# The first chunk prepared in all eight PSUM banks, and the last chunk finished in pieces

## What was changed

The preparation of the first chunk places its tiles over all eight banks. All four Z tiles are projected ahead of the rank-128 projection, and the four matmuls ahead of softplus follow each other. In the last two chunks the carry copies are left out. Of the last chunk's last state GpSimd multiplies two row blocks and VectorE the other two, one by one. The last chunk's gate, transposes, projection, result, residual and store then go tile by tile (128 tokens each), the transposed tile in the bank that the sum had held, and the projection of tile i in bank 4 + i. The new semaphores are left out here.

```diff
...
 JOBS = ("X0", "X1", "X2", "X3", "G0", "G1", "DT", "DL0", "DL1", "DL2", "DL3", "YF0", "YF1", "YF2", "YF3", "BC", "OUT0",
         "OUT1", "BT", "DUT0", "DUT1", "DUT2", "DUT3", "Z0", "Z1", "Z2", "Z3", "XN0", "XN1")
 CLAIMS = sorted(JOBS, key=lambda name: CLAIMED[name])
-FIRST_CLAIMS = ("X0", "X1", "X2", "X3", "Z0", "Z1", "DT", "Z2", "DL0", "Z3", "DL1", "DL2", "DL3", "BC", "BT", "DUT0",
-                "DUT1", "DUT2", "DUT3", "XN0", "XN1")
+FIRST_CLAIMS = {"X0": 0, "X1": 1, "X2": 2, "X3": 3, "Z0": 6, "Z1": 7, "Z2": 4, "Z3": 5, "DT": 0, "DL0": 1, "DL1": 2,
+                "DL2": 3, "DL3": 0, "BC": 6, "BT": 7, "DUT0": 1, "DUT1": 2, "DUT2": 3, "DUT3": 0, "XN0": 6, "XN1": 7}
 
 FIRST_TURN, BANK_A, BANK_B = -2, 6, 7
 
 
 def claims_of(turn):
     if turn < 0:
-        return FIRST_CLAIMS if turn == -1 else ("XN0", "XN1")
-    needs = {"G": turn < CHUNKS, "Y": turn >= 1, "O": turn >= 1, "XN": turn < CHUNKS - 2}
+        return tuple(FIRST_CLAIMS) if turn == -1 else ("XN0", "XN1")
+    needs = {"G": turn < CHUNKS, "Y": 1 <= turn < CHUNKS, "O": 1 <= turn < CHUNKS, "XN": turn < CHUNKS - 2}
     return [name for name in CLAIMS if needs.get(name.rstrip("0123"), needs.get(name[0], turn < CHUNKS - 1))]
 
 
 PLACE = {}
-count = [0, 0]
+count = [0] * 8
 for turn in range(FIRST_TURN, CHUNKS + 1):
     for name in claims_of(turn):
-        k = BANK_OF[name]
-        PLACE[turn, name] = (BANK_A, BANK_B)[k], count[k]
-        count[k] += 1
+        number = FIRST_CLAIMS[name] if turn < 0 else (BANK_A, BANK_B)[BANK_OF[name]]
+        PLACE[turn, name] = number, count[number]
+        count[number] += 1
 
 
 def build(nc, a, out):
...
         xn2_in = sem("xn2_in")
         x1_in = sem("x1_in")
         scan_set = sem("scan_set")
-        full = {BANK_A: sem("full_a"), BANK_B: sem("full_b")}
-        freed = {BANK_A: sem("freed_a"), BANK_B: sem("freed_b")}
+        full = [sem(f"full{i}") for i in range(8)]
+        freed = [sem(f"freed{i}") for i in range(8)]
         x_padded = sem("x_padded")
         tap_ready = sem("tap_ready")
         conv_step = sem("conv_step")
...
                         store_c(q + 1)
             store_chunk(CHUNKS - 2)
             load_x1(CHUNKS - 1)
-            store_chunk(CHUNKS - 1)
-            sp.wait_ge(stored, 16 * CHUNKS)
+            for i in range(TPC):
+                at = tiles_of(CHUNKS - 1).start + i
+                sp.wait_ge(tile_done, i + 1)
+                sp.dma_start(out[:, at:at + 1, :], g_out[(CHUNKS - 1) % B][:, i:i + 1, :]).then_inc(stored, 16)
+            sp.wait_ge(stored, 16 * (CHUNKS - 1 + TPC))
 
 
 
...
 
             for d in range(DB):
                 make_du(-1, d)
+            def last_state(h):
+                for d in range(DB // 2):
+                    pool.wait_ge(scan_done, unit(CHUNKS - 1, DB * (DS - 1) + d + 1))
+                    pool.wait_ge(c_loaded[1], 64 * CHUNKS)
+                    pool.tensor_tensor(h[:, d, :], h[:, d, :], c_bc[:, STATE_BUFS - 1, :], ALU.mult).then_inc(part_pool, 1)
+
             for q in range(CHUNKS):
                 for n in range(DS):
                     g = DS * q + n
                     h = hst[n % STATE_BUFS]
+                    if g == CHUNKS * DS - 1:
+                        last_state(h)
+                        break
                     pool.wait_ge(scan_done, unit(q, DB * n + DB))
-                    pool.tensor_copy(carry1[q % B][:, n, :], h[:, :, CH - 1]).then_inc(carry_done, 1)
+                    if q < CHUNKS - B:
+                        pool.tensor_copy(carry1[q % B][:, n, :], h[:, :, CH - 1]).then_inc(carry_done, 1)
                     pool.wait_ge(c_loaded[n // 2 % 2], 64 * q + 16 * (n // 4 + 1))
-                    pool.wait_ge(carry_done, g + 1)
+                    if q < CHUNKS - B:
+                        pool.wait_ge(carry_done, g + 1)
                     c = c_bc[:, n % STATE_BUFS, :].unsqueeze(1).broadcast_to([P, DB, CH])
                     pool.tensor_tensor(h[:], h[:], c, ALU.mult).then_inc(hc_ready, 1)
                     for d in range(DB):
...
                         spread_du(q, n + SPREAD_LEAD)
                     if q >= 1 and n in POOL_RES:
                         residual(q - 1, POOL_RES.index(n))
-            for h in range(2):
-                residual(CHUNKS - 1, h)
+            for i in range(TPC):
+                o_st = g_out[(CHUNKS - 1) % B][:, i, :]
+                pool.wait_ge(tile_gated, i + 1)
+                pool.wait_ge(x1_in, 16 * CHUNKS)
+                pool.tensor_tensor(o_st, o_st, x1[:, i, :], ALU.add).then_inc(tile_done, 1)
 
 
 
...
                     elif q + 1 < CHUNKS:
                         spread_du(q + 1, u + AHEAD - UNITS)
                     slot(q, u)
-            for d in range(DB):
-                turn_y(CHUNKS, d)
+            for i in range(TPC):
+                act.wait_ge(tile_turned, i + 1)
+                act.copy(y_fin[:, :, i * P:(i + 1) * P],
+                         bank[i][:].rearrange("p (d t) -> p d t", t=P)).then_inc(tile_copied, 1)
 
 
 
...
             for d in range(DB):
                 for part in range(KC - 1):
                     conv(-1, d, part)
-            for i in range(2):
+            for i in range(TPC):
                 z_part(-1, i)
             dt_rows(-1)
-            z_part(-1, 2)
             make_delta(-1, 0)
-            z_part(-1, 3)
-            for d in range(1, DB):
+            bc(-1)
+            make_delta(-1, 1)
+            turn_b(-1)
+            for d in range(2, DB):
                 make_delta(-1, d)
-            bc(-1)
-            turn_b(-1)
             for k in range(KB):
                 turn_xn2(-1, k)
             for q in range(CHUNKS):
...
                     v.tensor_tensor_scan(h[:, d, :], dA[:, at % DA_BUFS, :], bank[4 + u % 2][:],
                                          carry1[q % B][:, n, d:d + 1], ALU.mult, ALU.add).then_inc(scan_done, 1)
                     slot(q, u)
+            last = hst[(DS - 1) % STATE_BUFS]
+            for d in range(DB // 2, DB):
+                v.wait_ge(scan_done, unit(CHUNKS - 1, DB * (DS - 1) + d + 1))
+                v.wait_ge(c_loaded[1], 64 * CHUNKS)
+                v.tensor_tensor(last[:, d, :], last[:, d, :], c_bc[:, STATE_BUFS - 1, :], ALU.mult).then_inc(part_dve, 1)
+
+            def tile_result(i):
+                g = g_out[(CHUNKS - 1) % B][:, i, :]
+                v.wait_ge(tile_out, i + 1)
+                wait_freed(v, CHUNKS - 1, "G1")
+                v.tensor_tensor(g, bank[TPC + i][:, 0:D], g, ALU.mult).then_inc(tile_gated, 1)
+
             for i in range(TPC):
-                gate_y(CHUNKS - 1, i)
-            for h in range(2):
-                result(CHUNKS, h)
+                v.wait_ge(y_tile, i + 1)
+                v.wait_ge(z_ready, CHUNKS)
+                z = zy[(CHUNKS - 1) % B][:, i, :]
+                v.tensor_tensor(z, bank[i][:], z, ALU.mult).then_inc(y_gated, 1)
+                if i >= 2:
+                    tile_result(i - 2)
+            for i in range(2, TPC):
+                tile_result(i)
 
 
 
...
             for d in range(DB):
                 for k in range(KB):
                     x_half(-1, d, k)
-            for i in range(2):
+            for i in range(TPC):
                 for k in range(KB):
                     z_part(-1, i, k)
             for d in range(DB):
                 low_rank(-1, "DT", 0, DR, d)
-            for k in range(KB):
-                z_part(-1, 2, k)
-            dt(-1, 0)
-            for k in range(KB):
-                z_part(-1, 3, k)
-            for d in range(1, DB):
+            for d in range(DB):
                 dt(-1, d)
             for d in range(DB):
                 low_rank(-1, "BC", DR, 2 * DS, d)
...
                 turn_du(-1, d)
             for k in range(KB):
                 turn_xn2(-1, k)
+            for i in range(2):
+                wait_freed(pe, -1, f"Z{2 + i}")
+            for d in range(DB):
+                wait_freed(pe, -1, f"DUT{d}")
             spread(0, 0)
             for q in range(CHUNKS):
                 for u in range(UNITS):
...
                         if q >= back:
                             add_up(q - back, n, d)
                     slot(q, u)
-            for n in range(DS - 3, DS):
+            for n in range(DS - 3, DS - 1):
                 for d in range(DB):
                     add_up(CHUNKS - 1, n, d)
+
+            def add_last(d, i):
+                last = hst[(DS - 1) % STATE_BUFS]
+                return pe.matmul(bank[i][:, d * P:(d + 1) * P], last[:, d, i * P:(i + 1) * P], ident[:],
+                                 is_transpose=True, start=False, stop=(d == DB - 1))
+
             for d in range(DB):
-                turn_y(CHUNKS, d)
-            for h in range(2):
-                for part in range(TPC):
-                    out_proj(CHUNKS, h, part)
+                if d < DB // 2:
+                    pe.wait_ge(part_pool, d + 1)
+                else:
```

(36 more changed lines are left out.)

## The program it belongs to

```python
xn = _layernorm(x)
x_, z = split(W_in @ xn)                      # 512 + 512 rows
xc = silu(causal_conv4(x_) + conv_b)
dt, Bm, Cm = split(W_x @ xc)                  # 128 + 16 + 16 rows
delta = softplus(W_dt @ dt + b_dt)
for t in time:                                # 16 states for each of 512 rows
    state = exp(delta_t * A) * state + (delta_t * xc_t) * B_t
    y_t = sum_n(state * C_t)
y = (y + D * xc) * silu(z)
s = W_out @ y + b_out
g = silu(binarized_linear(xn))
x = x + s * g
```

## Where the time went without the edit

| what | us |
|---|---|
| median of 3 runs | 1624.05 |
| the profiled execution, its own time | 1623.97 |
| its span in the profile | 1622.1 |
| TensorE busy, of the span | 1498.0 |
| VectorE, ScalarE, GpSimd busy | 1030.5, 930.7, 914.5 |
| mean granted TensorE clock, of full | 0.959 |
| first transpose of the second layer's input starts, at | 673.62 |
| the rank-128 projection for softplus (L1396) starts, at | 701.51 |
| first scan starts, at | 740.10 |
| last scan ends, at | 1580.97 |
| GpSimd's product of the last state, from, to | 1583.87, 1588.37 |
| VectorE's first gate of the last chunk starts, at | 1592.13 |
| last store issued, at | 1613.51 |

### Its profile

The page is one execution under the profiler, slowest core; times in us unless marked ns, Lnnn a source line. Parts: engine busy times, 40 slices in busy tenths (PEclk is TensorE's granted clock), DMA queues, the critical chain, the costliest instruction groups (busy, mean ns, idle before and its releaser), DMA issues.

```text
span 1622.1 us, 22047 instructions
## 1 busy us (share of the span) xinstructions
PE 1498.0 (92%) x7878; PEld 1042.0 (64%) x7878; DVE 1030.5 (64%) x1381; ACT 930.7 (57%) x1539; POOL 914.5 (56%) x486
## 2 busy tenths in 40 slices
PE   3999998999999999667989999999999999999985
PEld 3744444666665656325667777877777778777873
DVE  5655543222323232327889898898998988988970
ACT  1222222222222222138998989888989899899850
POOL 3111110222222222114898897988988989889992
PEclk8599999999999999778999999999999999999996
DMA  9911111111111111101111121121210201202111
GB/s 317 410 59 39 52 52 59 56 49 55 45 61 56 59 57 40 44 0 53 41 53 53 40 79 40 40 79 41 75 54 30 92 27 48 70 28 79 40 40 39
DMA packets 48088, 107.52 MB, mean 66 GB/s; under 512 B 5487, under 2 KB 31215, under 8 KB 47350
## 3 DMA queue, kind: packets, MB, share of 16 engines
q1 hardware_dynamic: 40854, 85.20, 15.4%
q0 software_dynamic: 7136, 21.01, 3.9%
HBM read 76.77 MB, written 31.00 MB: 66 GB/s over the span
## 4 chain that ended last, share of the span: by engine, by line
PE 67%; POOL 11%; DVE 8%; ACT 7%; issue 5%; DMA 1%; DVEq 0%; SPq 0%; POOLq 0%; ACTq 0%
PE bank L1292 15%; PE bank L1251 9%; PE bank L1469 8%; POOL hst L578 8%; PE bank L1310 7%; PE bank L1486 7%; DVE hst L1175 4%; PE bank L1396 4%; ACT dbuT L762 3%; ACT dA L771 3%; PE bank L1430 2%; PE bank L1300 2%; PE bank L1380 2%; POOL dbuT L564 2%; PE bank L1404 2%
## 5 line engine op out<-in xcount | busy, mean ns | idle before, releaser
L1175 DVE TENSOR_TENSOR_SCAN hst<-dA,carry,bank 128x512 f32<-128x512 f32 x512 | 631.9, 1267 | 64.6 <-PE bank L1469 62.6
L578 POOL TENSOR_TENSOR hst<-hst,c_bc 128x2048 f32<-128x2048 f32 x128 | 583.0, 4555 | 18.6
L771 ACT ACTIVATE dA<-delta,negA 128x512 f32<-128x512 f32 x512 | 356.9, 711 | 8.8 <-DVE hst L1175 8.7
L1469 PEld LDWEIGHTS bank<-ident,dbuT 128*128 128x128 f32 x2048 | 241.2, 142 | 157.6 <-DVE hst L1175 75.7
L1469 PE MATMUL bank<-ident,dbuT 128*128 128x128 f32 x2048 | 317.4, 278 | 24.7 <-DVE hst L1175 20.6
L1486 PE MATMUL bank<-ident,hst 128*128 128x128 f32 x2048 | 297.2, 274 | 11.3 <-POOL hst L578 11.1
L762 ACT ACTIVATE dbuT<-duT,bT 128x512 f32<-128x512 f32 x384 | 272.3, 710 | 6.0 <-PE bank L1469 6.0
L1486 PEld LDWEIGHTS bank<-ident,hst 128*128 128x128 f32 x2048 | 238.8, 141 | 12.9 <-POOL hst L578 12.9
L527 POOL TENSOR_TENSOR x_sb<-x_sb,neg_half 128x1 f32<-128x1 f32 x35 | 23.1, 659 | 290.2 <-DVE x_sb L1036 290.2
L644 ACT ACTIVATE sg_z<-bank 128x512 f32<-128x512 f32 x70 | 41.8, 597 | 187.4 <-PE bank L1292 187.4
L1018 DVE TENSOR_TENSOR sg_a<-sg_z,bank 128x512 f32<-128x512 f32 x70 | 48.1, 687 | 153.2 <-ACT sg_z L644 153.2
(11 more groups left out here) (191 smaller groups left out, 1837.0 us busy)
## 6 DMA issues: line engine op xcount, KB each, us to landing
c_bc<-c_rows SPq DMA_DIRECT2D x64, 512.0 KB, 3.7
sorted_x<-sg_a SPq DMA_DIRECT2D x12, 387.0 KB, 11.8
x_sb<-sorted_x SPq DMA_DIRECT2D x35, 129.0 KB, 2.4
x_sb<-in_x SPq DMA_DIRECT2D x8, 512.0 KB, 6.9
w_g<-in_w_g SPq DMA_DIRECT2D x1, 4096.0 KB, 20.5
w_u<-in_w_u SPq DMA_DIRECT2D x1, 4096.0 KB, 28.7
w_d<-in_w_d SPq DMA_DIRECT2D x1, 4096.0 KB, 38.2
x_mix<-x_sb SPq DMA_DIRECT2D x1, 4096.0 KB, 44.7
```

The lines of the kernel that those rows point to most:

```text
L578: pool.tensor_tensor(h[:], h[:], c, ALU.mult).then_inc(hc_ready, 1)
L771: act.activation(dA[:, at % DA_BUFS, :], delta[q % B][:, d, :], ACT.Exp, scale=negA[:, d, n:n + 1]).then_inc(dA_ready, 1)
L1175: v.tensor_tensor_scan(h[:, d, :], dA[:, at % DA_BUFS, :], bank[4 + u % 2][:], carry1[q % B][:, n, d:d + 1], ALU.mult, ALU.add).then_inc(s ...
L1469: ins = pe.transpose(bank[4 + u % 2][:, i * P:(i + 1) * P], dbuT[(DS * q + n) % DBU_BUFS][:, i, d * P:(d + 1) * P], ident[:])
```

## Expected

Three stretches, each bound by its own chain: preparation (matmul, softplus, delta through two banks), last two chunks (GpSimd), end (TensorE from the first gate). Gains 22.5 + 6 + 11 = 39.5 us, so 1584.5 us, range 1577 to 1593.

## On the chip

New time over old: 0.9758, so faster.

The changed kernel took a median of 1584.57 us in 4 runs (1583.52 to 1585.34), the kernel before 1624.28 us in 4 (1621.68 to 1624.78). The ratio is 0.9758, 95% interval 0.9741 to 0.9775: faster by 39.7 us. The profiled execution after took 1585.34 us, with a span of 1583.5 us (1622.1 before).

What follows compares the result with a forecast made beforehand.

Steps and rivals of the forecast that it cites:

- Preparation: Before the first scan: with free banks TensorE never idles after the first tiles, softplus starts near 699.2 us; gain 22.5 us.
- Copies: Last two chunks: GpSimd alone bounds 1436 to 1588 us; some 27 carry copies, about 0.28 us each, go; gain 6 us.
- End: After the last scans: first gate 4 to 5 us earlier, last store issued near 1603 us and shorter; gain 11 us.
- The smaller last store: End of the kernel: the last store is a quarter as large and takes 1 us less, within the 11 us.
- The other side: Dense chunks: shifted start costs TensorE clock; 5% less over 840 us costs 44 us, giving 1629 us; slower 0.015.
- the term for the clock: Behind the first gate: TensorE's tile work takes 11 us at full clock, some 13.5 us if it stays low at first.

## Looking back

### Why the prediction was right in its sum, and where its terms were off

The main cause of the 39.7 us is the preparation of the first chunk, and in it the PSUM banks: with all eight of them TensorE and ScalarE no longer wait for each other. The preparation alone took the kernel from 1624.2 to 1600.95 us. The new end alone gave 12.2 us, and leaving out the carry copies 4.5 us.

**Preparation: 22.5 us forecast, 23.25 us measured alone.** The chain was read rightly: nothing overlaps this stretch, TensorE's next matmul waited for the delta of the block before it to free a bank, and ScalarE then waited for TensorE. With free banks the four blocks of softplus took 9.8 us (10.1 forecast, 17.6 before). With the banks alone, in the old order of the work, the kernel took 1603.0 us, so the banks carry 21.3 us of it. Two small misses in the size. The rank-128 projection started at 692.20 us where 694 was forecast: the convolution no longer waited for a bank, and the Z tiles ran at full clock (four in 7.03 us, where two had taken 7.6 us at half clock). And the forecast's own times (softplus from 699.2 us, 10.1 us long, the last copy's end 3.4 us behind it, at 735.68 us before) give 23.0 us and not 22.5 us; it took the start of the old copy against the end of the new one. The first scan came 24.15 us earlier in the profiled execution and the second chunk 23.4 us; the 0.8 us between them is not given back by the change, as the kernel with the old preparation and the new end also took 107.6 us for its first chunk, like the runs with the new one (107.0 to 108.0 us). The Trainium skill, in "TensorE: Matmul & The Clock Gate", section "Part 1: The HAM clock gate", says that throttled is the default and that activity releases it. The trace agrees: with TensorE no longer waiting on banks it was busy 20.88 instead of 17.82 us between 684 and 708 us, and its granted clock there was 0.99 instead of 0.79.

**Copies: 6 us forecast, 4.5 us measured by putting them back.** This is the step whose size was off: it took a chain of waits on one engine, GpSimd from 1436 to 1588 us without a gap, and charged nearly each of some 27 copies (25 lie on that stretch) with 0.28 us, with 1.6 us of discount for the scans. Each copy does take 0.3 us out of the step from product to product (4.51 us instead of 4.8). But after a few states without them GpSimd had caught up and waited, 3.2 us for the scans and 1.9 us for TensorE in the last chunk. Of 7.6 us there was 4.5 us left: 2.0 us by which the scans of the last chunk ended earlier after its start (90.1 us in the run that had the copies left out and the last state in one piece, 92.1 us with the copies), and 2.5 us behind the last scan (19.2 instead of 21.8 us to the last residual's end), of which 1.9 us is that GpSimd was less late with its last products. The 90.1 us is of one execution; the changed kernel's own had 91.8 us, with a dip of the clock in it (see the last section).

**End: 11 us forecast, 12.2 us measured alone.** The first gate was to come 4 to 5 us earlier. With the new end alone it came 3.8 us earlier after the last scan than with the old end (8.9 instead of 12.7 us); the 4.8 us between the two profiled executions also holds the copies, and a dip of the clock before the last scan (see the last section). With the last state multiplied in one piece again the kernel took 1588.4 us, 3.8 us more. The work behind the gate was forecast at 13.5 us of TensorE, on the assumption that the clock stayed low at first, plus 1.3 us. It took 12.8 us in all, product and residual included, at a granted clock of 1.00, TensorE busy for 11.05 of 13 us. Here the term for the clock was too large: TensorE's longest wait before the last state's additions had shrunk from 4.04 to 0.57 us, and the clock did not fall. How much of the 8.5 us gained behind the gate is the clock and how much the work by tiles, no run separates. Even with a wait of 3.7 us put back it fell to 0.50 for only some 3.5 us.

**The smaller last store: 1 us forecast, nothing measured.** The last store was a quarter as large and landed in 1.7 us instead of 2.6 us. But the span ended 8.6 us after GpSimd's last residual in both kernels, and in every other run with either end. In the kernel before, the queue engine had seen its store land by 1616.15 us, 6 us ahead of the span's end, while the drain that closes GpSimd's program ran until 1621.9 us. The store was not on the path; the residual on GpSimd is.

**The other side.** The forecast's way to a slower kernel was a lower clock in the dense chunks. From the second chunk to the last, chunk starts are 23.33 to 23.38 us earlier than before, so none of these chunks is longer. The mean clock was 0.983 to 0.984 in all four executions of the changed kernel, against 0.958 to 0.975 in those of the kernel before that were timed beside the other runs.

So the sum was right (1584.5 us forecast, 1584.57 us measured) partly because errors cancelled: the copies 1.5 us too high and the store 1 us, against 0.75 us too low at the preparation and about 2 us in the rest of the end. The stated range was narrower than its terms: 19 to 24, 3 to 8 and 5 to 14 us add up to 27 to 46 us, which is 1578 to 1597 us, where 1577 to 1593 was given.

### What to carry to other kernels

Work that stands ahead of a pipeline, or behind it, has all PSUM banks to itself and should not keep the two that the steady state leaves for it: each reuse of a bank makes TensorE wait for an engine that is itself waiting for TensorE, and here that was 21 of 23 us. Where one engine fills a whole chain of waits, ask how far the next limit lies before charging each of its instructions: 27 copies of 0.28 us each were worth 4.5 us, as GpSimd, without them, soon waited for the scans. And at the very end look at what the last instruction of each engine still has behind it; a smaller store brings nothing when another engine closes later.

### What the runs showed of the hardware

**VectorE's product held up beside GpSimd.** VectorE's product of a quarter of the last state, both inputs in SBUF, took 5.48 us once and 0.68 us the other time (instructions, shortest, median, longest ns; then its timeline):

```profile
L1208 DVE TENSOR_TENSOR hst<-hst,c_bc x2: 679/3077/5475, 1555.5 to 1560.9; 128x512 f32<-128x512 f32 x2
```

```profile
1555.53 6.08 DVE L1208 TENSOR_TENSOR hst<-hst,c_bc 128x512 f32<-128x512 f32 x2
1556.75 1.26 POOL L568 TENSOR_TENSOR g_out<-g_out,x 128x512 f32<-128x512 f32 x1
```

The long one is the first. It began while GpSimd was in a product, lasted through GpSimd's residual and GpSimd's two quarters (until 1560.45 us), and ended at 1561.0 us. VectorE's next product, which began at 1560.93 us with GpSimd done, took 0.68 us. So the two engines did not share the last state side by side. With the copies put back, where the overlap fell otherwise, VectorE's took 3.69 and 1.76 us, and GpSimd's residual and first quarter 1.72 and 1.71 us instead of 1.26 us; the kernel with the new end alone showed the same to within 0.02 us. The Trainium skill, in "GPSIMD Engine Reference", section "1. Specifications", lists GpSimd's SBUF interfaces as shared with VectorE, with contention for VectorE instructions that have two SBUF inputs. The traces agree on the contention. Whether four quarters on GpSimd alone, or an order without this overlap, would be faster was not tried.

**Dips of the clock that come and go.** In the profiled execution of the kernel before, the clock was 0.60 from 1552 to 1556 us, after TensorE had waited 2.5 us for GpSimd; the chunk took 93.8 us, about 1.7 us more than in the four other runs that keep the copies (92.0 to 92.1 us). These had the same wait of 2.5 us, and a clock of 1.00. In the profiled execution of the changed kernel it was 0.66 from 1468 to 1473 us, in a stretch with waits of up to 0.6 us, and its last chunk took 1.7 us more than in the run that differs only in multiplying the last state in one piece (91.8 and 90.1 us):

```profile
1468.00:1473.00 5.00, 4.55 (x27) 4.32 (x25) 3.08 (x3) 5.00 (x9) 4.86 (x2) 0.66 0.33 105
```

So 1.7 us of a difference between two single executions can be such a dip; the split of the gain therefore rests on medians of 4 runs. What sets off a dip, these runs do not show. The 1.2 us between first and last scan in the two profiled executions, read alone, would have hidden part of what the copies are worth: it is 2.0 us in the last chunk less 0.8 us of scatter in the first.
